# One adaLN block on 8 cores: small vectors turned on TensorE, gate-weight copies in the projection, the first layer's second product in fp32r terms

## Chip, cores and metric

The kernel runs on the 8 cores of one Trainium2 chip. Each core works on its own two of the 16 batches ("lanes"); nothing is exchanged. The time is device microseconds of the slowest core. Line numbers (L630) are those of the kernel before, as in its profile. TensorE is PE in the rows (PEld its weight loads), VectorE DVE, ScalarE ACT, GpSimd POOL, SyncE SP.

## What is computed

Per batch, with 512 tokens of 256 values (fp32 throughout):

```
mod = silu(c) @ wmod            -> sa, ca, ga, sb, cb, gb     (ga, gb kept away from 0)
h   = layernorm(x) * (1 + ca) + sa
x   = x + ga * attn(h)          one head over 512 tokens, weights w_q w_k w_v w_out with biases
h   = layernorm(x) * (1 + cb) + sb
x   = x + gb * ffn(h)
ffn: 2 layers of
    local attention (8 heads, window 128, rotary), out through wo, residual
    h = layernorm(shift(x)) * lg + lb
    a, g = split(h @ w1 + b1);  u = a * gelu(g)               u has 682 values
    x = x + u @ w2 + b2
```

## The kernel before, in words

**Stages.** Everything is in one program with hand-made semaphores; each engine's stream is a fixed order, written in `first_G`, `Q_beside_G`, `Q_beside_F`, `F_last` and `S`. `first_G` loads and prepares weights and runs the global attention of lane 0; `Q_beside_G` runs that of lane 1 beside the first projection. Then four passes follow, o = 0 to 3 (layer o // 2, lane o % 2). A pass has a projection (`q_proj`, L805, three fp32r terms), `S(o)` (the local attention: scores L852, mask and minimum L1454, exponentials L1119, transposes L868 with copies L1129, values L884, wo L935), then the feed-forward part: `f_stats`, `f_norm`, `f_turn`, `f_w1` (L976), and `f_w2` (L998), which runs inside the next pass's `S`. The feed-forward part of pass o stands beside the projection of pass o + 1.

**fp32r terms.** A weight or activation is split in two fp32r parts, high (a copy) and low (the difference); a product is the sum of high by high, high by low and low by high. L805, L976 and L935 do so. `f_w2` (L998) does not: its operands are fp32, six chunks of `u` (five of 128 rows and one of 42) for each of four token tiles, and each fp32 product shows as two records in the trace.

**The start.** SP issues all loads, in this order: x of lane 0, ident, b_q, b_k as columns, w_q, w_k, the two halves of c as columns, the first 512 columns of wmod, b_v as a column, w_v, w_out, b_out, x of lane 1, the rest of wmod, wqkv of layer 0, rope, many small columns, the mask; then w2, and, after GpSimd's memset L1649, w1. A column load takes 4 bytes per packet. TensorE begins with WARM = 5 dummy products (L630) on a zeroed tile, waits for ident, b_q, b_k, w_q and w_k, and makes w_q by w_k with b_k as an extra column (L634, `w_turn`). Then `mod_cols(0)` (L677) waits for wmod, c and ScalarE's Silu (L1009); `g_turn` (L703), `w_bias` (L643), `w_out_turn` (L623), `g_query` (L717), `w_fold` (L658, L661) follow in this order.

**w1's high copies.** `w_high_part` (L1179, ScalarE) makes the high part of w1 in four pieces of 128x704 (L1187 those of wqkv), at steps n = 6, 8, 10 and 12 of `S(o)`: w1 of layer 0 in S(0), wqkv of layer 1 in S(1), w1 of layer 1 in S(2). GpSimd makes the low parts (L1623).

**f_w1 and f_w2.** In `f_w1` TensorE makes gate and value of chunk c, ScalarE the Gelu (L1212, L1215), VectorE `u` (L1577). TensorE takes `f_w2` of pass o - 1 in nine pieces at steps n of `S(o)` given by `w2_parts` (tile 0 is complete at n = 2, tile 1 at 5, tile 2 at 8, tile 3 at 13 for o - 1 < 2). `oT_high_part` (L1159) copies the attention's output of tile w at n = 12, 16, 19 and at the end.

```
for c in range(c0, c1):
    last = pe.matmul(w2_bank(o, t)[:, 0:D], u_chunk(o, c)[u_rows(c), tile(t)],
                     w2_sb[u_rows(c), c, :], start=(c == 0), stop=(c == UC - 1))
```

## Time and profile before

| | us |
|---|---|
| three timed runs | 422.96, 420.89, 419.23 (median 420.89) |
| profiled execution | 422.1 |
| its span, slowest core (core 0) | 420.3 |
| spans of the eight cores | 420.3, 415.2, 413.8, 415.5, 414.8, 416.3, 414.9, 418.5 |
| busy on core 0: TensorE, VectorE, ScalarE, GpSimd | 393.0, 299.1, 219.5, 170.8 |

The span runs from the first to the last instruction of a core; the execution's own time lies 1.8 us above it. Busy time is summed over the whole program, whose stages have different limits, so what an edit is worth is read from its own stretch. "Granted clock" is TensorE's, as a share of its higher level of 2.4 GHz; 0.50 is the lower level, 1.2 GHz.

### The profile page before, as it was taken

What the parts mean: (1) busy time and instruction counts of PE and PEld (TensorE: products, weight loads), DVE (VectorE), ACT (ScalarE), POOL (GpSimd) and SP (SyncE); (2) the same over time, 40 slices, a digit from 0 to 9 for tenths busy, and PEclk for the clock granted to TensorE, in tenths of its full rate; (3) what the DMA queues carried; (4) which work ended last, traced back from release to release, by engine and by line L of the source; (5) the groups of instructions that cost most, each with busy time, mean ns of one, the idle gap of its engine ahead of it and who ended that gap; (6) DMA issues with size and microseconds to landing.
All of it is one profiled execution on the core that took longest, in us unless ns stands there. A gap on an engine that the chain in (4) does not pass through costs nothing.

```text
span 420.3 us, 7004 instructions; the slowest of 8 cores (413.8 to 420.3 us)
## 1 busy us (share of the span) xinstructions
PE 393.0 (93%) x2424; PEld 304.7 (73%) x2424; DVE 299.1 (71%) x893; ACT 219.5 (52%) x543; POOL 170.8 (41%) x188
## 2 busy tenths in 40 slices
PE   8899999898789999999999899999999998998896
PEld 3866875676458877776888677768886775787794
DVE  3314977979998689758949878698589767834543
ACT  1144413443898246469962644798347376833320
POOL 1000558765103999403505768033159600000490
PEclk9579999999789999999999999999999998999999
DMA  6854311000100030000042000006000000000011
GB/s 174 294 121 100 122 63 50 1 2 5 48 0 8 15 130 29 0 1 2 2 142 64 5 2 0 0 2 170 18 9 2 1 0 2 2 12 9 6 51 50
DMA packets 22195, 17.96 MB, mean 43 GB/s; under 512 B 9932, under 2 KB 20112, under 8 KB 22160
## 3 DMA queue, kind: packets, MB, share of 16 engines
q1 hardware_dynamic: 22160, 17.52, 13.9%
q8 instruction: 19, 0.31, 0.3%
q14 instruction: 16, 0.13, 0.1%
HBM read 14.37 MB, written 2.10 MB: 39 GB/s over the span
## 4 chain that ended last, share of the span: by engine, by line
PE 56%; DVE 20%; POOL 6%; DMA 5%; ACT 5%; issue 4%; SPq 1%; DVEq 0%; POOLq 0%; ACTq 0%
PE bank L976 10%; PE bank L998 9%; PE bank L868 5%; PE bank L852 5%; PE bank L884 4%; PE bank L935 4%; PE bank L805 4%; DMA half_shift<-f 4%; DVE share_b L1442 2%; PE bank L717 2%; POOL rn L1724 2%; DVE share_b L1421 2%; DVE ss L1404 2%; ACT share_a L1119 2%; DVE share_b L1419 2%
## 5 line engine op out<-in xcount | busy, mean ns | idle before, releaser
L805 PE MATMUL bank<-wqkv_sb,hTq 128*128 128x512 f32 x288 | 72.8, 401 | 1.5 <-DVE share_b L1421 1.0
L976 PE MATMUL bank<-hTf,w_sb 128*128 128x512 f32 (+1 forms) x330 | 66.7, 353 | 3.4 <-DVE hTf L1395 1.5
L1119 ACT ACTIVATE share_a<-share_a,lowest 128x256 f32<-128x256 f32 (+1 forms) x128 | 60.4, 476 | 11.6 <-DVE lowest L1454 11.4
L805 PEld LDWEIGHTS bank<-wqkv_sb,hTq 128*128 128x128 f32 x288 | 52.7, 188 | 15.7 <-DVE share_b L1421 3.1
L976 PEld LDWEIGHTS bank<-hTf,w_sb 128*128 128x128 f32 x330 | 52.5, 189 | 14.3 <-DVE hTf L1395 3.1
L1454 DVE CUSTOM_DVE_ANT_0 share_a<-bank,mask 128x256 f32<-128x256 f32 (+1 forms) x128 | 44.2, 384 | 12.9 <-PE bank L852 12.4
L1724 POOL TENSOR_TENSOR rn<-ss,minus_half 128x16 f32<-128x16 f32 x16 | 46.9, 2930 | 1.3
L1467 DVE TENSOR_SCALAR share_a<-share_a,rs 128x256 f32<-128x256 f32 (+1 forms) x128 | 42.0, 370 | 2.3
L868 PE MATMUL bank<-ident,share_a 128*128 128x128 f32 x224 | 37.2, 289 | 5.6 <-ACT share_b L1129 3.3
L868 PEld LDWEIGHTS bank<-ident,share_a 128*128 128x128 f32 x224 | 25.4, 144 | 19.1 <-issue 11.2
L1609 POOL TENSOR_TENSOR rstd<-mv,eps_t 128x2 f32<-128x2 f32 (+1 forms) x12 | 2.4, 196 | 90.4 <-DVEq L1552 67.3
L1129 ACT ACTIVATE share_b<-bank 128x512 f32<-128x512 f32 (+1 forms) x64 | 34.0, 532 | 9.7 <-PE bank L868 9.6
L852 PE MATMUL bank<-kT_area,qT 64*128 64x256 f32 (+1 forms) x256 | 37.6, 396 | 0.0
L852 PEld LDWEIGHTS bank<-kT_area,qT 64*128 64x128 f32 x256 | 24.2, 196 | 8.9 <-issue 5.9
L884 PE MATMUL bank<-share_b,v_sb 128*64 128x128 f32 x448 | 28.0, 276 | 0.0
L1722 POOL TENSOR_SCALAR ss<-ss 128x16 f32<-128x16 f32 x16 | 6.4, 400 | 49.1 <-DVE ss L1404 49.1
L1616 POOL TENSOR_TENSOR f<-f,mod_bc 128x256 f32<-128x256 f32 x24 | 17.9, 775 | 20.3 <-PE bank L788 20.1
L884 PEld LDWEIGHTS bank<-share_b,v_sb 128*64 128x64 f32 x448 | 24.1, 137 | 2.5 <-issue 1.8
L1086 ACT ACTIVATE share_b<-bank 128x512 f32<-128x512 f32 x26 | 15.0, 602 | 19.9 <-PE bank L805 19.9
L1623 POOL TENSOR_TENSOR w_sb<-w_st,w_sb 128x256 fp32r<-128x256 f32 (+1 forms) x24 | 17.2, 746 | 18.5 <-ACT w_sb L1179 18.5
L1119 ACT ACTIVATION_READ_ACCUMULATOR share_a<-share_a,lowest 128x1 f32 x128 | 24.6, 193 | 0.0
L1421 DVE TENSOR_TENSOR share_b<-bank,tab 128x256 f32<-128x256 f32 x64 | 23.8, 412 | 0.0
(180 smaller groups left out, 753.0 us busy)
## 6 DMA issues: line engine op xcount, KB each, us to landing
w_st<-in_L_ffn_wqkv_dram SPq DMA_DIRECT2D x2, 1536.0 KB, 11.1
w_st<-in_L_ffn_w_dram SPq DMA_DIRECT2D x4, 640.0 KB, 4.0
w_sb<-in_L_ffn_w_dram SPq DMA_DIRECT2D x2, 640.0 KB
x<-in_L_attn_x_dram SPq DMA_DIRECT2D x2, 512.0 KB, 7.3
share_a<-in_L_wmod_dram SPq DMA_DIRECT2D x1, 1024.0 KB, 13.3
x_spill<-x SPq DMA_DIRECT2D x2, 512.0 KB, 3.1
attn_wT<-in_L_ffn_wo_dram SPq DMA_DIRECT2D x2, 512.0 KB, 4.8
w_st<-x_spill SPq DMA_DIRECT2D x2, 512.0 KB, 5.3
```

The source lines that it names most:

```text
L805: last = pe.matmul(ps[j][:], hTq[:, a, c, tile(t)], wqkv_sb[:, b, c, j * INNER:(j + 1) * INNER], start=(n == 0), stop=(n == len(TERMS) - 1))
L852: last = pe.matmul(sim_bank(k, h)[:, sim_cols(k, keys.stop - keys.start)], qT[rows, m, tile(w)], kT[rows, m, keys], start=True, stop=True)
L868: last = pe.transpose(prob_bank(n)[:, tile(a)], prob[:, w % 2, m, h, tile(j)], ident[:])
L884: last = pe.matmul(pv_bank[h * DH:(h + 1) * DH, tile(m)], v_sb[:, w - 1 + j, (2 * m + h) * DH:(2 * m + h + 1) * DH], probT[:, w % 2, h, (2 ...
L976: last = pe.matmul(w1_bank(o, k)[:, 0:width], w1_sb[:, b, q, at:at + P], hTf[:, a, q, tokens], start=(n == 0), stop=(n == len(TERMS) - 1))
L998: last = pe.matmul(w2_bank(o, t)[:, 0:D], u_chunk(o, c)[u_rows(c), tile(t)], w2_sb[u_rows(c), c, :], start=(c == 0), stop=(c == UC - 1))
L1119: act.activation(keys, keys, ACT.Exp, bias=lowest[:, k:k + 1], scale=-1.0, accum_out=sums[:, k:k + 1]).then_inc(exp_ready, 1)
L1129: act.activation(probT[:, w % 2, :, 2 * m * P + first:2 * (m + 1) * P], prob_bank(n)[:, 0:2 * width].rearrange("p (h k) -> p h k", h=2), A ...
L1421: last = dve.tensor_tensor(halves(terms[:, j])[:, :, 1 - s, :], halves(ps[j][:])[:, :, s, :], tab[:, layer, 2 * j + 1, t:t + 1, s * DH // ...
L1454: dve.tensor_tensor_reduce(prob[:, w % 2, m, h, lo:2 * P], sim_bank(n, h)[:, sim_cols(n, width)], mask[:, lo:2 * P], 1.0, HIGHEST, ALU.add ...
L1467: last = dve.tensor_scalar(keys, keys, rs[:, 2 * n + h:2 * n + h + 1], None, ALU.mult)
L1724: pool.tensor_tensor(rn[:, t, :], ss[:, t, :], minus_half[:, 0:2 * HEADS], ALU.pow).then_inc(rn_ready, 1)
```

## The change

Three edits.

*Small vectors.* c (two rows) and b_k, b_q, b_v (one row each) are loaded as rows of 256 values into `small_rows`, with ident, by ScalarE's DMA queue; SP no longer loads them. Behind six dummies instead of five TensorE turns the rows with two transposes into the last ten columns of bank 6; ScalarE copies b_k out, takes Silu of c, copies b_q and b_v. L634 waits for the first copy, `w_bias` and GpSimd's `w_fold` for the last.

*Gate weight's copies.* The four L1179 of w1 of layer 0 leave S(0): two stand after the projection of tile 0, two after the last `g_pT_tile` of lane 1.

*Second product.* For passes 0 and 1 `u` and w2 are split in high and low parts. ScalarE copies each chunk of `u` (high), VectorE subtracts (low), one chunk behind `u` itself in `f_w1`. The low part lies over `oT_parts`, so ScalarE's `oT_high_part` of the next pass waits for `f_w2` of that tile. For the five full chunks there are three products, for the short one two (its low rows are packed beside its high ones, with w2's rows repeated by extra loads). GpSimd splits w2 of layer 0 (`w2_parts`) ahead of the memset L1649; w2 of layer 0 is loaded right behind wqkv, ahead of rope, and by five DMAs instead of two. Passes 2 and 3 keep fp32.

```diff
-    WARM = 5
+    WARM = 6
+    SMALL = B + 3
...
+            p["w_high"](o, 0)
             p["g_score"](g, 3, T)
...
             p["g_pT_tile"](g, T - 1)
+            p["w_high"](o, 1)
             p["g_pv"](g, 0)
...
-            sp.dma_start(ident[:], ident_in).then_inc(qk_loaded, 16)
-            sp.dma_start(bqkv_col[:, 0], col(b_q)).then_inc(qk_loaded, 16)
-            sp.dma_start(wk_more[:, :, D], col(b_k)).then_inc(qk_loaded, 16)
...
-                    for c in range(C):
-                        sp.dma_start(c_T[:, c], c_in[:, chunk(c)].rearrange("b p -> p b")).then_inc(mod_in_loaded, 16)
...
-                    sp.dma_start(bqkv_col[:, 2], col(b_v)).then_inc(vo_loaded, 16)
...
+                if l == 0:
+                    sp.dma_start(w2_raw[REST:GATE_AT, HC], w2[l, 0:GATE_AT - REST]).then_inc(w2_loaded, 16)
+                    sp.dma_start(w2_raw[GATE_AT:GATE_AT + REST, HC], w2[l, HC * P:HID]).then_inc(w2_loaded, 16)
+                    sp.dma_start(w2_raw[GATE_AT + REST:P, HC], w2[l, 0:GATE_AT - REST]).then_inc(w2_loaded, 16)
 
             load_raw_qkv(0)
+            load_w2(0)
...
-            load_w2(0)
-
             sp.wait_ge(w_st_cleared, 1)
...
+                pe.wait_ge(small_loaded, SMALL_IN)
+                for c in range(C):
+                    last = pe.transpose(small_bank[:, c * SMALL:(c + 1) * SMALL], small_rows[:, chunk(c)], ident[0:SMALL, 0:SMALL])
+                last.then_inc(small_turned, 1)
                 pe.wait_ge(qk_loaded, QK_IN)
+                pe.wait_ge(small_read, 1)
...
-                    pe.wait_ge(u_ready, nth(o, UC, c1))
+                    pe.wait_ge(u_split if splits_u(o) else u_ready, nth(o, UC, c1))
...
+                    high, low = u_high(o, c)[:, tile(t)], u_low(o, c)[:, tile(t)]
+                    products = [(high, w2_sb), (high, w2_low)] + ([(low, w2_sb)] if c < HC else [])
+                    for n, (u, w) in enumerate(products):
+                        last = pe.matmul(w2_bank(o, t)[:, 0:D], u, w[:, c, :], start=(c == n == 0), stop=(c == HC and n == 1))
...
-            act.wait_ge(mod_in_loaded, MOD_IN)
-            act.activation(silu_c, c_T, ACT.Silu).then_inc(silu_ready, 1)
+            act.dma_start(small_rows[0:B], c_in).then_inc(small_loaded, 16)
+            for r, b in enumerate((b_k, b_q, b_v)):
+                act.dma_start(small_rows[B + r:B + r + 1], b.rearrange("(a d) -> a d", a=1)).then_inc(small_loaded, 16)
+            act.dma_start(ident[:], ident_in).then_inc(small_loaded, 16)
+
+            act.wait_ge(small_turned, 1)
+            small = small_bank.rearrange("p (c r) -> p c r", c=C)
+            act.activation(wk_more[:, :, D], small[:, :, B], ACT.Copy).then_inc(small_read, 1)
+            act.activation(silu_c, small[:, :, 0:B], ACT.Silu).then_inc(silu_ready, 1)
+            act.activation(bqkv_col[:, 0:3:2], small[:, :, B + 1:].rearrange("p c r -> p r c"), ACT.Copy).then_inc(small_read, 1)
...
-                    if n in (6, 8, 10, 12):
+                    if o and n in (6, 8, 10, 12):
                         w_high_part(o, (n - 6) // 4, (n - 6) // 2 % 2)
...
+                if o and splits_u(o - 1):
+                    act.wait_ge(w2_filled, nth(o - 1, 4, w + 1))
...
+            def u_high_out(o, s, c):
+
+                rows, tokens = u_rows(c), span(o, s)
+                act.wait_ge(u_ready, nth(o, UC, s * UC + c + 1))
+                if c == HC and o and s == 0:
+                    act.wait_ge(w2_filled, nth(o - 1, 4, 4))
+                act.activation(u_high(o, c)[rows, tokens], u_whole(o, c)[rows, tokens], ACT.Copy).then_inc(u_high_ready, 1)
...
+            def u_low_out(o, s, c):
+
+                rows, tokens = u_rows(c), span(o, s)
+                dst = u_rest[GATE_AT:GATE_AT + REST, tokens] if c == HC else u_low(o, c)[:, tokens]
+                dve.wait_ge(u_high_ready, nth(o, UC, s * UC + c + 1))
+                dve.tensor_tensor(dst, u_whole(o, c)[rows, tokens], u_high(o, c)[rows, tokens].bitcast(F32), ALU.subtract).then_inc(u_split, 1)
...
+            def w2_parts():
+
+                pool.wait_ge(w2_loaded, 16 * 5)
+                for c in range(UC):
+                    last = pool.tensor_copy(w2_sb[:, c], w2_raw[:, c])
+                last.then_inc(w2_high, 1)
+                pool.wait_ge(w2_high, 1)
+                for c in range(UC):
+                    last = pool.tensor_tensor(w2_low[:, c], w2_raw[:, c], w2_sb[:, c].bitcast(F32), ALU.subtract)
+                last.then_inc(w2_ready, 1)
...
             def w_split():
 
+                w2_parts()
                 clear_w1_padding(0)
```

## Rows read from the trace of the kernel before

**Rows 1.** All cores: span and mean granted TensorE clock.

```profile
core 0: 420.3 us, clock 0.972
...
core 2: 413.8 us, clock 0.986
```

**Rows 2.** TensorE in order of time, core 0: start us, us, instructions [idle before].

```profile
1.44 6.41 PE L630 MATMUL bank<-u_last 128*128 128x512 f32 x10 [1.44 <-DVE u_last L1223]
...
7.91 2.00 PE L634 MATMUL bank<-f,share_b 128*128 128x257 f32 x8
...
12.51 3.54 PE L677 MATMUL bank<-u_more,share_a 128*128 128x2 f32 x16 [2.59 <-ACT u_more L1009]
...
26.74 1.46 PE L658 MATMUL bank<-v_sb,share_b 128*128 128x256 f32 x6
```

**Rows 3.** TensorE in order of time, core 2.

```profile
9.12 2.00 PE L634 MATMUL bank<-f,share_b 128*128 128x257 f32 x8 [0.90 <-DMA f<-in_L_attn_w_k_dram]
...
11.28 1.92 PE L677 MATMUL bank<-u_more,share_a 128*128 128x2 f32 x16 [0.15 <-ACT u_more L1009]
...
19.23 1.89 PE L658 MATMUL bank<-v_sb,share_b 128*128 128x256 f32 x8
```

**Rows 4.** TensorE in order of time, core 6.

```profile
9.53 2.00 PE L634 MATMUL bank<-f,share_b 128*128 128x257 f32 x8 [1.35 <-DMA f<-in_L_attn_w_k_dram]
...
11.67 1.92 PE L677 MATMUL bank<-u_more,share_a 128*128 128x2 f32 x16
...
21.30 1.89 PE L658 MATMUL bank<-v_sb,share_b 128*128 128x256 f32 x8
```

**Rows 5.** Other engines in order of time, core 0, first 48 us.

```profile
4.80 0.47 SPq L511 DMA_DIRECT2D share_a<-in_L_wmod_dram  x1
...
12.16 0.20 ACT L1009 ACTIVATE u_more<-u_more 128x4 f32<-128x4 f32 x1 [10.15 <-DMA share_a<-in_L_wmod_dram]
...
46.99 0.31 POOL L1649 MEMSET w_st<- 128x256 f32 x1 [25.01 <-DVE wqkv_sb L1358]
```

**Rows 6.** Core 0 by stretch: PE, PEld, DVE, ACT, POOL busy (count); PEclk; DMA; GB/s.

```profile
12.50:16.00 3.50, 3.49 (x17) 3.50 (x18) 0.00 (x0) 0.68 (x4) 0.40 (x1) 0.50 0.76 258
...
70.00:90.00 20.00, 18.73 (x90) 14.52 (x89) 15.28 (x25) 9.61 (x21) 16.85 (x16) 1.00 0.01 1
...
112.00:124.00 12.00, 9.16 (x63) 6.07 (x64) 11.61 (x56) 11.99 (x39) 0.41 (x1) 0.86 0.01 1
...
160.00:182.00 22.00, 20.80 (x101) 16.25 (x101) 16.52 (x26) 9.88 (x16) 12.94 (x10) 1.00 0.00 1
...
182.00:190.00 8.00, 8.00 (x50) 5.56 (x48) 5.19 (x34) 5.88 (x22) 0.00 (x0) 1.00 0.00 1
...
190.00:200.00 10.00, 10.00 (x73) 7.14 (x74) 8.89 (x43) 9.60 (x32) 3.56 (x5) 1.00 0.01 2
```

**Rows 7.** Groups by line and form, core 0: count, busy us, mean ns, idle.

```profile
L1179 ACT ACTIVATE w_sb<-w_st 128x704 fp32r<-128x704 f32 x8 | 6.3, 785 | 0.0
...
L1434 DVE TENSOR_TENSOR share_b<-share_b 128x512 f32<-128x512 f32 x16 | 10.9, 678 | 0.0
...
L1344 DVE TENSOR_TENSOR x<-x,f 128x512 f32<-128x512 f32 x2 | 1.8, 898 | 0.1
...
L1675 POOL TENSOR_TENSOR wo_low<-attn_wT,wo_sb 128x256 fp32r<-128x256 f32 x8 | 7.3, 945 | 0.2
```

**Rows 8.** The chain that ended last, S(0) and S(1): start us, us, what.

```profile
129.64 1.44 PE bank L935 x12
...
135.16 1.63 PE bank L935 x12
...
192.93 0.87 PE bank L998 x4
```

**Rows 9.** VectorE in order of time, core 0, second projection and f_w1.

```profile
170.07 1.22 DVE L1404 TENSOR_REDUCE ss<-share_b 128x16 f32<-128x1024 f32 x1 [2.59 <-ACT share_b L1086]
...
181.49 0.74 DVE L1577 SCALAR_TENSOR_TENSOR u_last<-bank,b_col,share_a 42x512 f32<-42x512 f32 x1 [1.32 <-ACT share_a L1215]
```

87 lines of the change are left out of this document (66 added, 21 removed).

## The prediction

> **What bounds the kernel now.** I read four views in this order. First the view of all cores, because the time is that of the slowest: core 0 spans 420.3 us, core 2 only 413.8 [rows 1]. Then TensorE in order of time on three cores, up to the fold of the output weight (L658). Core 0 reaches it at 26.74 us, core 2 at 19.23, core 6 at 21.30 [rows 2 to 4]. Span less that start is 393.6 on core 0 and 394.6 on core 2, so the spread between the cores is made in the first 27 us; the other five start L658 at 19.7 to 25.0. On core 0 TensorE ends the first weight product (L634) at 9.91, stands idle 2.59 us and goes on at 12.51. Behind that gap the granted clock is 0.50, the lower of the two levels [rows 6]: the sixteen L677 take 3.54 us against 1.92 on core 2, where the idle time was 0.15 us and the clock stayed up. What ended last before L677 is the first half of wmod: issued at 4.80 on SP's queue, with ScalarE's Silu waiting 10.15 us for it [rows 5].
>
> Third, busy time by stretch [rows 6]. In S(0), 112 to 124 us, ScalarE is busy 11.99 of 12 us and VectorE 11.61; TensorE has slack. In f_w1 beside the projection (160 to 182) TensorE has 20.80 of 22, VectorE 16.52, ScalarE 9.88. In S(1) (190 to 200) TensorE has 10.00 of 10, ScalarE 9.60. Fourth, the chain of waits: in S(1) it lies on TensorE alone from 181 to 212, in 44 pieces of the second product (L998; one of them in [rows 8]), the scores, the transposes and the values.
>
> The profiled execution took 422.1 us, 1.8 more than its span; the median of the three timed runs is 420.89, 1.2 below it. I make the sum against 422.1.
>
> **Part A, the start.** SP loses six issues of the kind that costs 0.47 us [rows 5]: ident, b_q, b_k, two of c, and b_v; five of them (2.4 us) stood ahead of wmod. So wmod is issued at about 2.4 instead of 4.80, and 1,280 four-byte packets of the column loads go. Silu started 7.36 us after wmod's issue; with that it lands near 9.8 instead of 12.1. Five issues move to ScalarE's queue, some 2.4 us there from 0.7 on; ident then lands by about 6, while TensorE is on its dummies.
>
> TensorE pays for this. Ten dummy records took 6.41 us [rows 2]; two more are at most 1.3 us by the mean, less since the last ones run at the higher level: I take 0.9, so the dummies end near 8.7 instead of 7.85. Two small transposes, a ScalarE copy of some 0.2 us and the wait for it stand before L634: an idle stretch of about 0.5 us. L634 starts near 9.5 (7.91, 9.12 and 9.53 before), on core 0 later by 1.6. It ends at 11.4, wmod is there, and L677 follows without a wait. Cores 2 and 6 show that course: from L634 to L658 it takes 10.11 us on core 2, and 11.77 on core 6, whose clock fell on the way all the same [rows 3, 4]. L658 so starts at 19.6 to 21.3. The slowest core counts, so I take 21.3: 26.74 - 21.3 = 5.4, less 0.4 since the early cores lose some of it later (394.6 against 393.6). A = -5.0, between -7.5 (every core as core 2) and +1.6 (clock lost all the same, L634 later).
>
> On core 2 eight transposes and the light w_bias follow L677, and the clock stayed up to L658. The Trainium skill, "TensorE: Matmul & The Clock Gate", Part 4 (PE-mode transpose), says that a transpose does not count as busy for the clock as other products do. By it the new transposes bridge nothing, and the time would be that of the first rival below; the trace does not decide, since core 6 lost its clock there and core 2 did not.
>
> **Part B, the gate weight's copies.** Four ScalarE copies of 0.785 us (L1179) [rows 7] leave S(0): 3.1 us. VectorE is next there, idle only 0.39 of 12 us [rows 6]; over the 18 us to 130 that makes 0.6, and with the edges I take B = -1.0, between 0 and -3.1. In the projection ScalarE was busy 9.61 of 20 us (70 to 90) [rows 6], so 3.1 more fit; w1's loads follow the memset at 46.99 [rows 5] and are in by then. Without that cover the copies would cost 3.1.
>
> **Part C, the second product in three terms.** Before, a pass has 48 records on L998, four in 0.87 us: 10.4 us. After: 17 products for each of four tiles, 68 of the kind of L935 (128x256, fp32r), twelve in 1.44 us, 0.12 each: 8.2 us; by the slower such group, 1.63 us, 9.2 [rows 8]. I take 0.125: 8.5. TensorE gains 1.9 a pass, between 1.2 and 2.2.
>
> Added in each of two passes: six ScalarE copies 128x512, by L1179 (704 columns) about 0.57 us each, 3.4 us; six VectorE subtractions, by L1434 0.68 us each, 4.1 us [rows 7]. Both lie in f_w1, where VectorE has 5.5 us idle and ScalarE 12 [rows 6]. The last pair does not hide: the last u is ready at 182.23 [rows 9], its copy ends near 182.8, its subtraction near 183.6. Queued behind them are VectorE's first mask_min, 1.4 us late, and ScalarE's table load and first exponential, 1.3 us late; TensorE waits some 0.3 us for the last chunk of tile 0. ScalarE stood idle 2.1 of the first 8 us of S(1) [rows 6], so most of the lateness is absorbed. Then ScalarE is the next limit: 0.4 us idle in 190 to 200. Of the 1.9 us I keep 1.0 a pass: C = -2.0, between -4.4 (all of it) and +2.8 (nothing gained, 1.4 us late twice). The new wait in oT_high_part (for w2_filled) never ends last: tile t's product is issued by step n = 2, 5, 8, 13, the part by n = 12, 16, 19 and later.
>
> w2's split on GpSimd is six copies and six subtractions, by L1675 0.945 us each at most 11.3 us, inside the 25.01 us that GpSimd waited before the memset [rows 5, 7]. w2's five DMAs (0.74 MB, about 2.5 us by an estimate of 300 GB/s) now pass ahead of rope and the small columns, first read behind that memset. Cost 0; if the split came after the memset's time, w1 would be later by as much, with over 15 us of slack before its copies.
>
> **Sum.** -5.0 - 1.0 - 2.0 = -8.0: 422.1 - 8.0 = **414.1 us**. I keep this against the median too, since what differs from run to run is likely the very start that A evens out.
>
> **Rivals.**
> *The clock falls all the same (A does not do what it is for).* The stretch from L677 to L658 begins with light work, and core 6 fell with no wait ahead of it [rows 4]. If all cores fall as early as core 0 did, the 2.59 us of idle time goes and L634's 1.6 us delay eats most of it: A = -1, and 422.1 - 1 - 1 - 2 = 418.1. Against it: core 2.
> *ScalarE is the bound in S(1) and S(2).* It is 96% busy there [rows 6] and later to start: C = 0, 417.1 with B at 0, 416.1 with B as above; I give 416.1.
> *All of it.* Every core as core 2 (-7.5), S(0) gives 2.9, C 3.7: 408.0.
> *Slower: VectorE fills up in f_w1.* The subtraction has both inputs in SBUF, as L1344 has: 0.898 us mean against 0.678 for L1434 of the same shape [rows 7]. From 0.9 each, 5.4 us meet 5.5 idle, and each further one delays the q and k work behind it, for which TensorE waits. Priced as serial: 5.4 + 1.4 a pass, 13.6 in all, 422.1 - 5 - 1 + 13.6 = 429.7. Against it: VectorE stood idle 2.59 us in one piece just where the first subtraction falls [rows 9].
> The Trainium skill, "SBUF — State Buffer", section "Who interferes with whom", says that a VectorE instruction with two SBUF inputs contends with GpSimd reading SBUF; the two rows agree in sign, since one L1344 ran beside GpSimd's.
>
> **How the numbers follow.** Forecast 0.55; clock lost 0.15; ScalarE bound 0.16; all of it 0.09; slower 0.05. About 1% (4.2 us) is what a measurement can tell from no change, so faster means below 416.7: nearly all of the forecast, two thirds of the ScalarE case and all of the third give 0.72; the rest is within 1% (0.23), slower 0.05. The range 409 to 420 holds the forecast and the first two rivals; it leaves out the slower one and most of the third.
>
> **What would show it.** Right: L677 on every core starts within 0.3 us of L634's end; L658 starts by 21.5 on the slowest core and the spans draw together; no L1179 in S(0), VectorE over 96% there; 68 products of 0.12 to 0.13 us a pass; S(1) shorter by about 1 us. Wrong: a granted clock of 0.50 between 10 and 25 us on most cores; new idle time of TensorE before the second product's last chunk or the projection's transposes; subtractions well over 0.8 us.

## The result and the profile after

| | before | changed |
|---|---|---|
| median of 17 executions each, us | 421.43 | 418.47 |
| ratio | | 0.9915, 95% interval 0.9894 to 0.9937 |
| profiled execution, us | 422.1 | 416.39 |

The change is worth 3.6 us (2.7 to 4.5), less than half of the 8.0 forecast. The two profiled executions stand 5.7 apart, so they flatter it; the ratio decides. Executions in which several cores ran most of the program at a lower granted clock are left out of all ratios.

The view of all cores of the changed kernel, two of its lines; the slowest is core 7.

```profile
core 0: 411.8 us, clock 0.990
...
core 7: 414.6 us, clock 0.979
```

Lines of the changed kernel: small transposes L666, w_q by w_k L672 (L634 before), `mod_cols` L715 (L677), `w_bias` L681, `g_query` L755, fold of the output weight L696 (L658), second product in terms L1045, `u` L1650, its subtraction L1662, moved weight copies L1236, mask L1527, y add L1604, GpSimd's split of wo L1767 and L1770.

**The start.** TensorE in order of time on core 7; it answers to [rows 2].

```profile
10.29 0.28 PE L666 MATMUL bank<-ident,small_rows 5*128 5x5 f32 x2 [1.09 <-DMA ident<-in_ident_dram]
10.93 1.98 PE L672 MATMUL bank<-f,share_b 128*128 128x257 f32 x8 [0.35 <-ACT f L1062]
12.81 1.95 PE L715 MATMUL bank<-u_more,share_a 128*128 128x2 f32 x16
...
22.36 1.89 PE L696 MATMUL bank<-v_sb,share_b 128*128 128x256 f32 x8
```

The 2.59 us for wmod are gone: L715 follows L672 at once. A new wait of 1.09 us for the five small loads stands ahead of the small transposes. (The profile names ident, which is issued last of the five; the landings of the five can't be told apart.) Core 0 of the same execution has none:

```profile
9.74 0.28 PE L666 MATMUL bank<-ident,small_rows 5*128 5x5 f32 x2
...
12.19 1.84 PE L715 MATMUL bank<-u_more,share_a 128*128 128x2 f32 x16
...
20.06 0.81 PE L696 MATMUL bank<-v_sb,share_b 128*128 128x256 f32 x3
```

L715 starts 0.62 us earlier here and L696 2.30 us: the other 1.7 us are lost behind the wait. Windows of 2 us of core 7 (busy times; the third number from the end is the granted clock) show how:

```profile
14.00:16.00 2.00, 2.00 (x20) 2.00 (x21) 0.86 (x3) 0.00 (x0) 0.00 (x0) 1.00 0.85 213
16.00:18.00 2.00, 2.00 (x14) 2.00 (x14) 1.00 (x3) 0.17 (x1) 0.00 (x0) 0.61 0.97 348
18.00:20.00 2.00, 2.00 (x4) 0.94 (x4) 1.68 (x8) 0.60 (x1) 0.04 (x1) 0.54 1.02 385
```

TensorE is busy in all six microseconds, and the granted clock still goes from 2.4 GHz (1.00) towards 1.2 (a mean of 0.54) in them. The last issue of the loads that the wait hung on, ident on ScalarE's queue of core 7:

```profile
L1058 ACTq DMA_DIRECT2D ident<-in_ident_dram x1: 365/365/365, 2.3 to 2.3; - x1
```

It was issued at 2.3 us, and L666 could start at 10.29: 8 us.

**S(0), without the four copies.** VectorE on core 3: first mask and first y add of pass 0.

```profile
100.46 0.28 DVE L1527 CUSTOM_DVE_ANT_0 share_a<-bank,mask 128x128 f32<-128x128 f32 x1
...
127.41 0.41 DVE L1604 TENSOR_TENSOR f<-f,bank 128x256 f32<-128x256 f32 x1
```

That is 26.95 us; before, the shortest of the cores has 27.96. The clock falls inside this stage on every core of both, on core 3 of the changed kernel late and at no cost. Cores with the same fall differ by as much: 28.98 before on core 2, 27.97 now on cores 2 and 5. The projection, where the copies now stand, takes 34.63 us on both kernels.

**The second product.** VectorE on core 0: the last `u` of pass 0 and the first y add of S(1), 29.65 us apart, against 31.03 before (181.49 [rows 9] to 212.52).

```profile
174.88 0.74 DVE L1650 SCALAR_TENSOR_TENSOR u_raw<-bank,b_col,share_a 42x512 f32<-42x512 f32 x1 [0.48 <-ACT share_a L1276]
...
204.53 0.41 DVE L1604 TENSOR_TENSOR f<-f,bank 128x256 f32<-128x256 f32 x1
```

Groups by line and shape on core 0 (count, then busy time, mean ns of one, idle time before them); they answer to [rows 7]:

```profile
L1662 DVE TENSOR_TENSOR oT_parts<-u_raw,u_high_hn 128x512 fp32r<-128x512 f32 x4 | 4.4, 1096 | 0.0
...
L1662 DVE TENSOR_TENSOR oT_parts<-u_raw,u_high_more 128x512 fp32r<-128x512 f32 x6 | 4.8, 802 | 0.0
```

The subtractions were priced at 0.68 us; they take 0.80 to 1.10 in the mean. What they cost is seen when all stages stand side by side. Each number is the median over the cores, and for S(0), where the clock falls at different moments, the shortest (in us):

| stage | before | changed | difference |
|---|---|---|---|
| fold (L658, L696) to projection | 42.58 | 42.58 | 0 |
| projection up to the first mask | 34.63 | 34.63 | 0 |
| S(0): first mask to first y add | 27.96 | 26.95 | -1.01 |
| f_w1 of pass 0: last y add to last u | 34.82 | 34.82 | 0 |
| S(1): last u to first y add | 31.04 | 29.65 | -1.39 |
| f_w1 of pass 1 | 34.97 | 35.77 | +0.80 |
| S(2) | 30.44 | 28.98 | -1.46 |
| y adds behind S(2) | 14.24 | 14.02 | -0.22 |
| f_w1 of pass 2 | 34.49 | 34.83 | +0.34 |

Part B comes to -1.0, part C to -1.9. With -3.6 in all, some -0.7 is left for the start.

### The profile page after: what moved, and what is told of

Its sections match the earlier page's. It is cut to its first block, busy times and chain, and to the rows that moved or that the text cites. A ratio compares the mean times of both kernels' runs of the same rounds, so it can differ in the third digit from the quotient of the medians.

```text
span 414.6 us, 7143 instructions; the slowest of 8 cores (409.7 to 414.6 us)
## 1 busy us (share of the span) xinstructions
PE 386.4 (93%) x2468; PEld 303.7 (73%) x2468; DVE 310.5 (75%) x905; ACT 228.5 (55%) x558; POOL 178.3 (43%) x200
## 4 chain that ended last, share of the span: by engine, by line
PE 47%; DVE 25%; ACT 9%; POOL 7%; issue 6%; DMA 6%; ACTq 0%; DVEq 0%; POOLq 0%
PE bank L1014 8%; ACT share_a L1174 4%; PE bank L906 4%; PE bank L843 4%; PE bank L890 4%; PE bank L973 4%; PE bank L1040 4%; DMA half_shift<-f 4%; PE bank L922 3%; DVE share_b L1515 3%; DVE share_a L1527 2%; DVE share_b L1494 2%; POOL rn L1820 2%; DVE ss L1477 2%; DVE share_b L1492 2%
## 5 line engine op out<-in xcount | busy, mean ns | idle before, releaser
L1174 ACT ACTIVATE share_a<-share_a,lowest 128x256 f32<-128x256 f32 (+1 forms) x128 | 60.2, 473 | 11.5 <-DVE lowest L1527 11.3
L1527 DVE CUSTOM_DVE_ANT_0 share_a<-bank,mask 128x256 f32<-128x256 f32 (+1 forms) x128 | 44.2, 386 | 7.9 <-PE bank L890 7.7
L1540 DVE TENSOR_SCALAR share_a<-share_a,rs 128x256 f32<-128x256 f32 (+1 forms) x128 | 43.0, 378 | 2.3
L906 PEld LDWEIGHTS bank<-ident,share_a 128*128 128x128 f32 x224 | 25.2, 145 | 19.4 <-issue 10.6
L1700 POOL TENSOR_TENSOR f<-f,mod_bc 128x256 f32<-128x256 f32 x24 | 17.7, 771 | 20.3 <-PE bank L826 20.1
L1494 DVE TENSOR_TENSOR share_b<-bank,tab 128x256 f32<-128x256 f32 x64 | 23.9, 415 | 0.0
```

Of the source, the lines that this page charges most:

```text
L906: last = pe.transpose(prob_bank(n)[:, tile(a)], prob[:, w % 2, m, h, tile(j)], ident[:])
L1174: act.activation(keys, keys, ACT.Exp, bias=lowest[:, k:k + 1], scale=-1.0, accum_out=sums[:, k:k + 1]).then_inc(exp_ready, 1)
L1494: last = dve.tensor_tensor(halves(terms[:, j])[:, :, 1 - s, :], halves(ps[j][:])[:, :, s, :], tab[:, layer, 2 * j + 1, t:t + 1, s * DH // ...
L1527: dve.tensor_tensor_reduce(prob[:, w % 2, m, h, lo:2 * P], sim_bank(n, h)[:, sim_cols(n, width)], mask[:, lo:2 * P], 1.0, HIGHEST, ALU.add ...
L1540: last = dve.tensor_scalar(keys, keys, rs[:, 2 * n + h:2 * n + h + 1], None, ALU.mult)
L1700: last = pool.tensor_tensor(dst[:, t], src[:, t], other(t), op)
```

## The experiments

**Question 1: is the start the part that failed, and is the rest worth what the stages say?** Two theories stood at first. By the one, parts B and C give little and the start gives what was forecast. By the other, the start gives almost nothing, since a new wait takes the place of the old and the clock falls behind it.

*The start alone* (the kernel before, with the change's lines for the small vectors and WARM = 6, and nothing else):

```diff
+    WARM = 6
+            act.dma_start(ident[:], ident_in).then_inc(small_loaded, 16)
+                pe.wait_ge(small_loaded, SMALL_IN)
...
+                pe.wait_ge(small_read, 1)
```

> The kernel before with Part A alone (small vectors loaded whole, six dummies); second product and gate weight as before. Theory T1 (Part A gains little, since TensorE's clock still falls on one or another of the eight cores between mod_cols and the fold, wait or no wait; B and C bring about 3 us): 420 us (419 to 421.5), the fold on the slowest core at 22 to 26 us with a granted clock of 0.50 ahead of it, and the time from the fold to the end as before, 392.6 to 395.1 us. Rival R1 (Part A brings all of the 3 us, B and C are used up on ScalarE and VectorE): 418.5 us, the fold 3 us earlier on the slowest core.

Measured: ratio 0.9979 (0.9948 to 1.0009), so -0.9 us, between -2.2 and +0.4.

*Everything but the start* (the changed kernel, with SP's column loads and WARM = 5 as before):

```diff
-                pe.wait_ge(small_loaded, SMALL_IN)
-                pe.wait_ge(small_read, 1)
...
+            sp.dma_start(ident[:], ident_in).then_inc(qk_loaded, 16)
```

> The changed kernel with the start of before (five dummies, columns loaded element by element). T1: 418.5 us (417.5 to 419.5), the fold on the slowest core at 25 to 27 us as before, and from the fold to the end 389.5 to 392.2 us, 3 less than before. R1 (B and C are used up): 421 us, and from the fold to the end 392.6 or more.

Measured: 0.9951 (0.9921 to 0.9980), -2.1 us (-3.3 to -0.8). The two halves add up to -3.0, within their intervals of the -3.6. So the start is the term that failed, and B and C are worth about what the stages show.

**Question 2: what costs the start its gain: the wait for the small loads, the light work behind it, or both?** By the wait theory the clock falls because TensorE stands idle for ident; whoever ends the wait keeps the clock. By the light-work theory it falls in the sixteen two-column products, transposes and one-column products that follow, wait or not; then products of full width in that stretch keep it.

*One product of zeros behind `mod_cols(0)`*, 128x512 into a bank that is free:

```diff
                 last.then_inc(cols_filled, 1)
+                if k == 0:
+                    pe.matmul(ps[0][:], u_rest[:, 0:P].bitcast(F32), u_rest[:].bitcast(F32), start=True, stop=True)
```

> The changed kernel with one more product of zeros (128x512, fp32, into bank 0) right behind mod_cols(0), ahead of the transposes of g_turn. T1: the clock holds on all eight cores up to the fold; each core pays 0.4 to 0.9 us for the product; the fold starts at 20.3 to 21.5 us on all of them, the spans draw together near 411.5 to 412.5, and the time is 415 us (414 to 416.5). Rival R2 (it is the landing of wmod and of ident that decides, not the clock): the fold on the slowest core at 22.4 to 24 us with waits of TensorE of 0.7 us and more ahead of L672 or L715, and 418.5 to 419.3 us. Rival R3 (the clock falls later all the same, in w_bias): the granted clock is 0.50 somewhere from 16 to 22 us on one core or more, and 417 to 419 us.

Measured: 0.9898 (0.9863 to 0.9933). L696 starts at 20.2 to 21.0 on six cores, one of them with a wait of 1.21 us for the small loads; two cores still lost the clock, one with a wait of 1.95 us for them, one with 0.99 us for wmod (23.1 and 24.4).

*A second such product* behind `w_bias`, into bank 6, twice: as the next run, and once more later beside the changed kernel on one chip.

> As the run with one more product of zeros, and a second one (into bank 6) behind w_bias. T1: as with one, each core later by another 0.4 to 0.9 us: 415.6 us (414.5 to 417). R2: 419 to 420 us. R3: here the clock holds up to the fold on all cores where it didn't with one, and it is the faster of the two by 1 us or more.

> The changed kernel with a product of zeros behind mod_cols(0) and one behind w_bias. The clock kept up to the fold on all eight cores, the fold at 20.8 to 22.6 us. If the slowest core's start is what the time of the changed kernel is lost by: 3 us less than the changed kernel beside it, ratio 0.984 to 0.987. If the falls of the clock in S(0) and S(3) (up to 1.7 us each) count as much by now: 0 to 1.5 us less, ratio 0.988 to 0.9915, and the slowest core is one that lost the clock there.

Measured: 0.9942 (0.9912 to 0.9973) and 0.995 (0.9919 to 0.9981), no better than the changed kernel, which beside the second has 0.9907 (below). The first profile shows the clock kept on all eight cores (L696 at 20.8 to 22.4); the profiled execution of the second took 943 us, twice the time of any other, and isn't read. Each product costs every core 0.94 us, from its start to the next instruction's (12.91 to 13.85 us on core 5 of the first). Why two of them gave no more, with the clock kept on all cores of that profile, is not settled; one core of a run below shows one way.

*Ident first of the five issues on ScalarE's queue*:

```diff
+            act.dma_start(ident[:], ident_in).then_inc(small_loaded, 16)
             act.dma_start(small_rows[0:B], c_in).then_inc(small_loaded, 16)
             ...
-            act.dma_start(ident[:], ident_in).then_inc(small_loaded, 16)
```

> The changed kernel with ident issued first on ScalarE's queue instead of fifth. Theory T2 (the clock falls on the cores where TensorE stands waiting for about 0.7 us or more in the start, and such waits now come from the landing of ident or of wmod's first half instead of from Silu): no wait for ident ahead of the small transposes (L666) on any core; L672 starts at 9.0 to 9.8 us; wmod becomes the last to land on more cores, with waits of 0.3 to 1.2 us ahead of L715, and the clock is lost on just those; the fold on the slowest core at 22 to 24 us; ratio to before 0.988 to 0.993 (the changed kernel has 0.9915). T1 (the clock falls in the light stretch whatever the waits): lost on two to four cores that show no wait; the same ratio.

Measured: 0.9938 (0.9905 to 0.9971), nothing gained. TensorE in order of time on core 3:

```profile
11.34 0.28 PE L666 MATMUL bank<-ident,small_rows 5*128 5x5 f32 x2 [2.19 <-DMA small_rows<-in_L_attn_b_v_dram]
...
28.18 1.89 PE L696 MATMUL bank<-v_sb,share_b 128*128 128x256 f32 x8
```

The profile now names b_v's row, a load of 1 KB, since it is issued last of the five. The last of the five landed 5.8 to 10.6 us after the first issue over the cores of this run, against 7.5 to 9.5 in the changed kernel: another order of the five doesn't bring them all in sooner.

*Ident first, and SP's further loads held until wmod is in*:

```diff
+            sp.wait_ge(mod_in_loaded, MOD_IN)
             sp.dma_start(bout_bc[:], bc(b_out)).then_inc(early_loaded, 16)
```

> As the run with ident first, and SP waits for wmod's first half before it issues b_out, the second x, wmod's second half, wqkv and w2, so that less shares the DMA engines with what TensorE waits for. T2: wmod lands by 9 to 10 us, no wait over 0.4 us ahead of L666, L672 or L715 on any core, the clock is kept up to the fold on at least seven of the eight, the fold starts at 19.3 to 20.5 us on those, the mean core's span is about 1 us below that of the changed kernel, ratio 0.984 to 0.990. T1: no waits, and the clock is lost on two to four cores all the same, the fold at 22 to 24 us on the slowest, ratio 0.991. A rival (the held loads are late): waits for x or wqkv later, in S(0) or ahead of it, and a ratio over 0.994.

Measured: 0.989 (0.9844 to 0.9936), too wide to tell from the changed kernel. w_k came last in place of the small rows (waits of 1.38, 1.08 and 1.00 us on cores 0, 4 and 6), and seven of eight cores lost the clock, four of them (1, 2, 5 and 7) without a wait worth the name, if late (L696 at 20.3 to 21.0). The expectation missed, and with it the wait theory in its plain form.

*Eight products of zeros at the start* in place of six (`WARM = 8`), so that TensorE is busy past the landing of the last small load; in two runs:

> The changed kernel with eight products of zeros ahead of the small transposes instead of six, so that TensorE works while ident and the small rows land. Theory T2 (a wait of TensorE in the start is what loses the clock): the products end at 10.1 to 11.5 us, no wait over 0.4 us ahead of L666 or L715 on any core, the clock is kept on all eight, the fold at 20.9 to 22.0 us on every core; the mean core 1 us later than the best of the changed kernel, the slowest 2 us or more earlier; ratio 0.985 to 0.990. Theory T1 (the light stretch from mod_cols to the fold loses it without any wait): the granted clock is 0.50 from 15 to 22 us on two cores or more that show no wait, the fold at 23 to 25 us there, ratio 0.992 to 0.996.

> The run with eight products of zeros once more, on another chip and in more rounds, since its first comparison had an interval of 4.6%. What the runs so far say: a core that waits 1.3 us or more for ident or a small row loses the clock from about 12 us on and reaches the fold at 24 to 28 us, 416.5 to 417.8 us of span; with eight products that wait is gone, and the worst core loses the clock only behind mod_cols: fold at 20.2 to 24.8 us on all cores, the largest span 414 to 415.5 us, ratio 0.985 to 0.989, faster than the changed kernel's 0.9907 to 0.9915. If the time is as with the changed kernel, 0.990 or more, the start's worst core is not what sets it.

Measured: 0.9873 (0.9644 to 1.0101, from two executions) and 0.9897 (0.9875 to 0.9918); the largest span of the second, 417.6 us, lies above the expected 414 to 415.5. No core of the sixteen waits for a load; each has only the pause of 0.36 us for ScalarE's copy ahead of L672. Yet five lose the clock, four in the first run and core 0 in the second. TensorE in order of time and the windows on core 0 of the second run:

```profile
11.19 0.28 PE L666 MATMUL bank<-ident,small_rows 5*128 5x5 f32 x2
...
13.64 1.84 PE L715 MATMUL bank<-u_more,share_a 128*128 128x2 f32 x16
...
24.78 1.46 PE L696 MATMUL bank<-v_sb,share_b 128*128 128x256 f32 x6
```

```profile
14.00:16.00 2.00, 2.00 (x20) 2.00 (x20) 0.23 (x2) 0.28 (x2) 0.00 (x0) 1.00 1.02 366
...
18.00:20.00 2.00, 2.00 (x7) 1.43 (x7) 1.32 (x7) 0.77 (x2) 0.32 (x2) 0.50 0.96 347
```

TensorE is busy 2.00 of 2 us in either window, and the clock is at 0.50 in the second. So the light work, with no more than that pause ahead of it, is enough to lose it, on some cores; the wait theory alone falls.

*Eight at the start and one behind `mod_cols(0)`*, in two runs:

> As the run with eight products of zeros, and one more behind mod_cols(0). T2: no better than eight alone, each core 0.9 us later, the fold at 21.8 to 22.9 us on every core, ratio 0.987 to 0.992. T1 and T2 together (both the wait and the light stretch lose it, and both covers are needed): here the clock is kept on all eight cores, the fold at 21.8 to 23 us, while with eight alone it is lost on some; ratio 0.987 to 0.992 here, over 0.991 there.

> The run with eight products of zeros and one more behind mod_cols(0) once more, for the same reason: the clock kept on all eight cores up to the fold, the fold at 21.3 to 22.6 us, spans of 411.5 to 415.5 us, those above 414 from cores that lost the clock in S(0) or S(3); ratio 0.984 to 0.989. If it is above 0.990, a clean start gives nothing that the eleven products don't cost again.

Measured: of the first a single execution can be compared, so there is no ratio. The second: **0.985 (0.983 to 0.9869)**, 417.91 against 424.23 us on its chip, 6.4 us under the kernel before. Its interval lies below that of the changed kernel (0.9894 to 0.9937) and touches nothing of the eight alone on the same chip (0.9875 to 0.9918). The changed kernel itself was not timed on that chip, so against it this is a comparison across chips, of one run. TensorE on core 0 of the second, then two lines of the view of cores:

```profile
11.38 0.28 PE L666 MATMUL bank<-ident,small_rows 5*128 5x5 f32 x2
...
13.83 1.84 PE L715 MATMUL bank<-u_more,share_a 128*128 128x2 f32 x16
...
15.53 1.10 PE L718 MATMUL bank<-u_rest 128*128 128x512 f32 x2
...
22.61 1.67 PE L696 MATMUL bank<-v_sb,share_b 128*128 128x256 f32 x7
```

```profile
core 4: 415.5 us, clock 0.983
...
core 7: 413.3 us, clock 0.985
```

Every core starts later than the best of the changed kernel (L696 at 21.3 to 22.6 over the 16 cores of both runs), none loses the clock, and the spans of all eight lie within 2.2 us. The slowest core gains, and the fastest give up some.

*The changed kernel once more*, as the companion on the chip of the next runs:

> The changed kernel as it is, on the same chip as the three runs beside it. Ratio 0.9915 (0.989 to 0.994); the clock lost ahead of the fold on two to five cores, the fold at 22 to 28 us on the slowest.

Measured: 0.9907 (0.9877 to 0.9936). Core 7, TensorE in order of time, and a window:

```profile
10.91 0.28 PE L666 MATMUL bank<-ident,small_rows 5*128 5x5 f32 x2 [1.89 <-DMA ident<-in_ident_dram]
...
14.04 3.41 PE L715 MATMUL bank<-u_more,share_a 128*128 128x2 f32 x16
...
27.76 1.46 PE L696 MATMUL bank<-v_sb,share_b 128*128 128x256 f32 x6
```

```profile
14.00:16.00 2.00, 2.00 (x11) 1.96 (x10) 0.00 (x0) 0.45 (x2) 0.00 (x0) 0.50 1.06 378
```

```profile
core 0: 411.2 us, clock 0.989
...
core 7: 417.7 us, clock 0.975
```

Here the wait is 1.89 us and the clock is at the lower level from the first weight product on; L696 starts at 27.76, later than the 26.74 of [rows 2]. Cores 1 and 2 waited 1.40 and 1.67 us and span 416.7 and 417.2. On the five others L696 starts by 20.2.

Counted over the 64 cores of the eight profiles that have the changed start (the changed kernel twice, the start alone, ident first, and four below and above that touch nothing of it):

| longest wait ahead of L715 | cores | clock lost before L696 | L696 starts at |
|---|---|---|---|
| under 0.45 us | 34 | 6 | 19.1 to 20.7 |
| 0.45 to 1.3 us | 18 | 17 | 21.0 to 24.6 |
| over 1.3 us | 12 | 12 | 23.9 to 28.2 |
| six and one or two products: 0.45 to 1.31 us | 12 | 2 | 20.0 to 27.8 |
| six and one or two: over 1.4 us | 2 | 2 | 23.1, 29.0 |
| eight products, no wait | 16 | 5 | 20.2 to 24.8 |
| eight and one, no wait | 16 | 0 | 21.3 to 22.6 |

The wait for ScalarE's copy, 0.35 us on every core, is not counted. The lines four and five are the runs with products behind `mod_cols(0)`, all remedies at once (at the end) among them; the two cores lost in the fourth waited for wmod or twice. Seven of the eight profiles with the changed start have a core in the third line. So with this start, and no full-width product in the light stretch, a wait of 0.45 us or more went with a lost clock on 29 of 30 cores; the one that kept it (core 7 of ident first) waited 0.62 us for wmod. With such a product a wait up to 1.31 us cost it on 2 of 12 cores, and above 1.4 us on both. The wait and the light work take the clock together.

Which of the cores without a wait lose it does not look like chance. With six products the six that fell are those whose small transposes L666 start earliest (8.23 to 8.62 us; the 28 that kept it start them at 8.82 to 10.20), and with SP's loads held the four start them at 8.40 to 8.99. With eight products the five that fell start them latest (10.96 to 11.40 against 9.93 to 10.74). So the moment at which the light stretch begins plays a part. No run moved it by itself, and why it matters is open. A product behind `mod_cols(0)` kept the clock on all 34 cores without a wait of 0.45 us, whatever that moment (8.48 to 11.38).

*Two and a filler in S(0)*: the two products of above and two more in TensorE's idle time ahead of S(0); and the *filler alone*, for a fall of the clock that some cores show there:

```diff
+                if t == T - 1 and o == 0:
+                    pe.wait_ge(qT_ready, nth(o, 4, t))
+                    for n in range(2):
+                        pe.matmul(ps[4][:], u_rest[:, 0:P].bitcast(F32), u_rest[:].bitcast(F32), start=True, stop=True)
```

> The changed kernel with both covers of the start and the two products ahead of S(0). The fold at 20.8 to 22.6 us on all cores, S(0) at 27 us; what is left is S(3), 27.5 or 29.1 us: spans of 411 to 414 us, ratio 0.983 to 0.987, faster than the changed kernel by over 1 us. If instead the covers only move the fall of the clock to a later stretch: some stretch behind S(0) that held its clock in all runs so far is longer by 1 us or more, ratio 0.990 or more.

> The changed kernel with two products of zeros (128x512, fp32, into bank 4) in the 2.75 us in which TensorE stands idle ahead of the first pass's last q and k transposes, right before S(0). If the fall of the clock at the start of S(0) comes from that idle time: S(0) takes 26.9 to 27.1 us on every core instead of 26.9 to 28.6, and the mean core gains 0.7 us. If it comes from the sparse work inside S(0): 27.5 us and more on half of the cores as now, no gain. The start as in the changed kernel, so the time hardly moves: ratio 0.989 to 0.9915.

Measured: 0.9946 (0.9914 to 0.9978) and 0.9903 (0.987 to 0.9936). The time shows no gain, but the filler does move the fall. In the changed kernel beside it, every core's clock falls 1.8 to 3.4 us into S(0); with the filler none of sixteen cores falls in the first 8 us, and five don't fall at all. Windows of 2 us, 2 us into S(0), of core 0 of the changed kernel and core 1 of the filler alone:

```profile
99.00:101.00 2.00, 1.85 (x8) 1.57 (x8) 1.97 (x13) 0.81 (x3) 0.00 (x0) 0.50 0.31 104
```

```profile
103.50:105.50 2.00, 1.85 (x16) 1.54 (x16) 1.96 (x13) 1.39 (x5) 0.00 (x0) 1.00 0.30 104
```

Eleven cores fall 8.4 to 10.9 us into the stage instead, and eight of them lose 0.4 to 1.5 us by it: S(0) takes 26.93 to 28.0 us with the filler alone and up to 28.46 with both, where 26.9 to 27.1 was expected on every core. So the idle time ahead makes the early fall, and what makes the later one is open. The run with both shows that products behind `mod_cols(0)` don't mend a long wait. Core 0, TensorE:

```profile
10.31 0.28 PE L666 MATMUL bank<-ident,small_rows 5*128 5x5 f32 x2 [1.45 <-DMA ident<-in_ident_dram]
...
28.99 1.89 PE L697 MATMUL bank<-v_sb,share_b 128*128 128x256 f32 x8
```

That core spans 420.7 us; on the seven others, with waits up to 0.59 us, the clock stayed up and the fold starts at 20.6 to 22.4.

**Question 3: part B, the copies back in S(0)**:

```diff
-                    if o and n in (6, 8, 10, 12):
+                    if n in (6, 8, 10, 12):
...
-            p["w_high"](o, 0)
-            p["w_high"](o, 1)
```

> The changed kernel with Part B undone: the four copies of w1 back in S(0). Theory (B is worth 1.0 us, and what hides the rest is VectorE, the next limit in S(0)): on cores where the clock does not fall in S(0), that stage takes 27.9 to 28.0 us instead of 26.9, all other stages stay within 0.1 us, ratio 0.994. Rival (B is worth nothing, and the shorter S(0) comes from C or from the clock): 26.9 us, ratio 0.9915. Rival (B is worth its whole 3.1 us, and what shows is lost to the clock): 29 us or more on every core.

Measured: 0.9956 (0.9909 to 1.0003), a loss of 1.7 us against the changed kernel, with an interval that reaches nothing at all, and the two ratios are from different chips; the stage decides. VectorE on core 5, whose clock falls where that of cores 0 and 3 of the kernel before does, 3.6 and 10.4 us into the stage (the lines are two lower in this kernel):

```profile
104.44 0.28 DVE L1525 CUSTOM_DVE_ANT_0 share_a<-bank,mask 128x128 f32<-128x128 f32 x1
...
132.42 0.41 DVE L1602 TENSOR_TENSOR f<-f,bank 128x256 f32<-128x256 f32 x1
```

27.98 us, the 27.96 of before. Cores with one fall from 1.6 to 8.4 us agree: 28.97 on core 0 here, 28.98 on core 2 before, 27.97 in the changed kernel.

**Question 4: part C, what bounds S(1) and S(2), and what costs 0.8 us in f_w1 of pass 1?** One theory for the first: TensorE still does, so each product that goes shortens them. The rival: ScalarE does now.

*Two terms*: leaves out the product of low `u` by high w2 and its subtractions, 20 products and five L1662 a pass.

```diff
-                    products = [(high, w2_sb), (high, w2_low)] + ([(low, w2_sb)] if c < HC else [])
+                    products = [(high, w2_sb), (high, w2_low)]
```

> The changed kernel without the third term of the first layer's second product: the 24 products of the low part of u with w2 and the VectorE subtractions that make that part are left out (the waits in their places stay). If TensorE still sets the time of S(1) and S(2) (my prediction's step, with ScalarE close behind): 24 products of 0.12 us less, 2.9 us, of which 1 to 2.9 come off the 29.65 us from the last u to the first output sum in S(1) and off the 29.0 us in S(2): 26.8 to 28.6 us. If ScalarE is the bound there by now: less than 0.6 us off, 29.0 us or more. And f_w1 of pass 1 goes from 35.8 to 34.9 us, since the subtractions that GpSimd stretched are gone.

Measured, one execution (417.98 us): S(1) 29.65 to 29.31, S(2) 28.98 to 28.91, f_w1 of pass 1 35.77 to 34.96. The windows of 182 to 192 us, of core 0 of the changed kernel and of core 2 of this one (TensorE, its weight loads, VectorE, ScalarE, GpSimd):

```profile
182.00:192.00 10.00, 9.49 (x82) 7.34 (x80) 9.49 (x44) 10.00 (x34) 3.54 (x5) 1.00 0.01 2
```

```profile
182.00:192.00 10.00, 8.46 (x72) 6.34 (x68) 9.35 (x43) 10.00 (x34) 4.09 (x6) 1.00 0.01 2
```

TensorE got a microsecond lighter, and the stages hardly shorter: ScalarE is busy 10.00 of 10 in both, and VectorE 9.49 and 9.35. The chain of waits in the same windows tells more. Before, it lies on TensorE throughout. On core 0 of the changed kernel VectorE's masks (L1527) and what follows them have most of it; on core 2 with two terms ScalarE has it all:

```profile
by line: DVE share_a L1527 35.3%; DVE share_a L1540 25.0%; issue 13.7%; PE bank L890 11.2%; DVE f L1671 6.6%; PE bank L1045 4.7%; DVE rs L1532 4.4%; DVE lowest L1527 0.8%; DVEq L1523 0.2%
```

```profile
by line: ACT share_a L1174 58.7%; ACT wqkv_sb L1244 22.0%; ACT share_b L1184 20.3%; issue 4.3%
```

Over all of S(1) the changed kernel's chain has 15.2 us on TensorE, 8.8 on VectorE and 3.8 on ScalarE (core 0), that of two terms 21.2 on ScalarE (core 2); over S(2) of the changed kernel it is 20.7 on ScalarE. So in S(1) TensorE still had half of the chain, and 20 products fewer gain 0.34 us before ScalarE holds it; in S(2) ScalarE is the bound by the chain. No run relieved ScalarE or VectorE, so what that would give is not shown.

*GpSimd's split of wo held until pass 1's subtractions are done*:

```diff
+                    pool.wait_ge(u_split, nth(o - 1, UC, UC))
                     wo_parts(1)
```

> The changed kernel with GpSimd's split of the second layer's wo held until the last subtraction of pass 1 (u_split) is done. Theory T3 (the 0.8 us that f_w1 of pass 1 became longer come from GpSimd's wo split, which now runs beside the VectorE subtractions and the last k rotation and stretches them from 0.68 to 1.25 and from 1.22 to 1.76 us): the last u of pass 1 is ready 34.9 us after its fourth output sum, not 35.8; from there to the first output sum of pass 2 29.0 us as now; in all 0.8 us less on every core, ratio 0.9895. Rival R4 (VectorE simply has more work there): still 35.7 to 35.9 us, ratio 0.9915. Rival R5 (wo is needed sooner): the next stage becomes longer by 1 us or more.

VectorE and GpSimd beside each other in f_w1 of pass 1, first the changed kernel on core 0, then this one on core 3:

```profile
250.01 0.86 DVE L1662 TENSOR_TENSOR oT_parts<-u_raw,u_high_more 128x512 fp32r<-128x512 f32 x1
250.80 1.76 DVE L1515 TENSOR_TENSOR share_b<-share_b,rn 128x1024 f32<-128x1024 f32 x1
...
253.14 1.25 DVE L1662 TENSOR_TENSOR oT_parts<-u_raw,u_high_more 128x512 fp32r<-128x512 f32 x1
```

```profile
250.41 2.74 POOL L1770 TENSOR_TENSOR wo_low<-attn_wT,wo_sb 128x256 fp32r<-128x256 f32 x2
```

```profile
249.36 0.67 DVE L1662 TENSOR_TENSOR oT_parts<-u_raw,u_high_more 128x512 fp32r<-128x512 f32 x1
249.96 1.21 DVE L1515 TENSOR_TENSOR share_b<-share_b,rn 128x1024 f32<-128x1024 f32 x1
...
251.75 0.68 DVE L1662 TENSOR_TENSOR oT_parts<-u_raw,u_high_more 128x512 fp32r<-128x512 f32 x1
```

```profile
255.07 1.04 POOL L1767 CAST wo_sb<-attn_wT 128x1024 fp32r<-128x1024 f32 x1 [6.84 <-DVE u_rest L1662]
```

Alone, the subtraction takes 0.67 to 0.68 us, the 0.68 of the prediction, and the rotation L1515 1.21; beside GpSimd's subtraction they take up to 1.25 and 1.76. Held back, f_w1 of pass 1 takes 34.92 to 35.05, and the 0.8 us are found. But S(2) goes from 28.98 to 29.49, where the split now stands: 0.3 net, and the ratio, 0.9966 (0.9923 to 1.0009), doesn't show it: one core of its profile had waited 1.98 us for the small loads.

*All remedies at once* (ident first, loads held, one product behind `mod_cols(0)`, wo held) came ahead of the eight products:

> The changed kernel with ident first, the later loads held, one product of zeros behind mod_cols(0), and the wo split held. T2 and T3: the fold at 20.2 to 21.3 us on every core with the granted clock at 1.00 up to it, f_w1 of pass 1 at 34.9 us, ratio 0.982 to 0.988; what is left of the spread between the cores (some 3 us) comes from S(0) and S(3), where the clock falls on some cores as before. If the start doesn't count at all: ratio 0.9895, from the wo split alone.

Measured: a single execution of seven can be compared, so there is no ratio. Its profile has L696 at 20.0 to 21.4 on seven cores and at 27.8 on core 2, which waited 0.65 and then 1.23 us: it had two waits in a row, while core 0 kept the clock through 1.31 us for w_k.

## Why the forecast was wrong

**Part A, forecast -5.0, measured about -0.8: the step that failed.** The first step to fail is "ident then lands by about 6, while TensorE is on its dummies", and with it "with that it lands near 9.8" for wmod. Both take the way from issue to landing from the order before and carry it to one in which the same loads are issued closer together. For ident the prediction cites no row, but the trace of before has one that gives its number, on core 0 (from issue to landing, the last figure, in us):

```profile
share_a<-in_L_wmod_dram SPq DMA_DIRECT2D x1, 512.0 KB, 7.3
...
ident<-in_ident_dram SPq DMA_DIRECT2D x1, 64.0 KB, 3.1
```

There ident was the second issue on SP's queue; over the cores it took 3.1 to 3.9 us. In the changed kernel, fifth on ScalarE's queue and with x, w_q, w_k and wmod issued in the same microseconds, the last of the five small loads landed at 8.2 to 10.3 us, 6.0 to 7.9 after ident's issue, and TensorE waits up to 2.8 us on some cores of the runs. wmod's first half took longer too. On core 7 of the changed kernel:

```profile
share_a<-in_L_wmod_dram SPq DMA_DIRECT2D x1, 512.0 KB, 10.5
```

It took 7.4 to 10.5 us over the cores, against 5.7 to 7.3 before. On core 0 it landed at 10.38, not far from the forecast (12.14 before), but over the cores at 9.7 to 12.8, where before it landed at 10.5 to 12.1. That L715 hardly waits for it (at most 0.99 us with the changed start) comes in good part from TensorE, which gets there at 11.5 to 12.8 in the changed kernel and ended L634 at 9.8 to 11.5 before. Why the loads take longer is open. The loads beside them are the likely reason, but with SP's further loads held w_k came late in place of the small rows, and ident on SP's queue ahead of the weights was not tried. The Trainium skill, "DMA: Bandwidth & Descriptors", section "Issuing engines are not separate DMA queues", says that issuing from several engines saves only the time of the issue. The trace is in keeping with it, since the loads issued from ScalarE landed no sooner.

The second step, "The slowest core counts, so I take 21.3", took core 6 for the worst case. With six products, seven profiled executions in eight have a core that waits over 1.3 us, and it starts the fold at 23.9 to 28.2, where the slowest before stood at 26.74. The rival *the clock falls all the same* (418.1; measured 418.47) names this result, with its A of -1. Its reason was half of the truth, and it rests on a row misread: "core 6 fell with no wait ahead of it" holds for L677, but two lines up in [rows 4] core 6 waits 1.35 us for w_k ahead of L634. The runs show two causes: with the changed start a wait of 0.45 us or more lost the clock on 29 of 30 cores, the light work without such a wait on 11 of 50 (six of 34 and five of 16). It is no rule for the kernel before. Its cores 2 and 4 waited 0.90 and 1.02 us for w_k and kept the clock up to L658 (19.2 and 19.7), and with the start of before in the changed kernel (everything but the start) core 0 kept it through 1.69 us and core 1 through 1.42 (fold at 20.25 and 20.57). What in the new order, with its small transposes and the second pause of 0.35 us, makes a shorter wait cost it was not tried. The Trainium skill, "TensorE: Matmul & The Clock Gate", Part 4, by which a transpose doesn't count as busy for the clock the same way, is in keeping with the cores that fell without a wait. The sixteen two-column products are as light, and no run here tells the two apart.

That the waiting cores make the time is shown for single executions: in the one with the waits of 1.40 to 1.89 us the three waiting cores have the three longest spans, 416.7 to 417.7, at a clock of 0.973 to 0.975. In about half of the changed kernel's timed executions the slowest core has this span and clock too; that it is the same wait there goes by this match only, since those executions have no trace.

**Part B, forecast -1.0, measured -1.0.** VectorE was next, as the windows had said [rows 6], and the copies cost nothing in the projection (34.63 us in both). That the stage came out so close is in part luck: the 0.6 us of VectorE's idle time were put up to 1.0 "with the edges", for which no row was given.

**Part C, forecast -2.0, measured -1.9, by another way.** The 0.12 us a product held: back to back the products start 0.11 to 0.13 us apart (174.86, 174.99, 175.10, 175.22, 175.34 on core 0). S(1) and S(2) gave 1.4 each, more than the 1.0 I kept, and ScalarE is the next limit there, in S(2) at once and in S(1) once 0.34 us more are gone: that rival had the mechanism half right and its price (nothing gained) wrong. The late start of the last pair didn't show. But 0.8 was lost in f_w1 of pass 1 and 0.3 in that of pass 2, which the sum had at nothing. So that the sum of part C came out within 0.1 is luck: stages that gave more and stages that lost set each other off. The slower rival had the mechanism of the first: L1662 is slowed beside GpSimd. It had the place wrong (only where the split of wo runs beside it) and the price too high. The Trainium skill, "SBUF — State Buffer", section "Who interferes with whom", was cited for this; the trace agrees, 0.68 alone and 1.25 beside GpSimd's subtraction. The loss in pass 2 was not tried alone.

## What to carry to other kernels

When loads are put in another order or closer together, do not carry over the time from issue to landing that one of them had before: here ident went from 3.1 us to over 6, and the half of wmod from 7.3 to as much as 10.5. Keep TensorE on real work past the moment at which the last small load may land. Here two more dummy products at the start and one behind the first narrow products gave -6.4 us in place of -3.6; that is one run on another chip, and its lead over the eight alone, on the same chip, is clear of noise. With eight cores the time is the worst draw of eight; a wait that one core in five draws was there in seven executions of eight, so look at the start on all cores of several executions before a term is taken from one. When an engine is relieved, name who is busy 95% beside it, look at the chain of waits again after each step, and ask who reads the same memory while the added work runs.

## What was not expected of the hardware

With eight products the granted clock fell to 1.2 GHz on 5 of 16 cores although TensorE had no idle time from its first product to the fold but the pause of 0.36 us ahead of L672. On these cores narrow products and transposes held it busy and didn't hold the clock; eleven others kept it. Further on, in S(0) and S(3), some cores of every kernel lose up to 1.7 us to a fall of the clock; two products put into the idle time ahead of S(0) took the early fall away, and a later one came on eleven of sixteen cores, of which the cause is open. On some chips the granted clock of several runs is 0.81 to 0.88 for long stretches, with the start changed or as before; the kernel before has no profile on those chips. One window of core 0, of the version with eight and one products:

```profile
26.00:42.00 16.00, 16.00 (x66) 10.73 (x65) 6.47 (x17) 6.26 (x9) 6.28 (x12) 0.84 0.44 69
```

There the way from the fold to the projection takes 43.3 to 46.5 us in place of 42.58, so each ratio is taken against the kernel before on the same chip.
